# Loads in the order of their need, bias columns from staged weight pieces, and an outer front spread over four steps

## The diff under test

Loads: only the first layer's attention columns come at once, and the rest of them, like the gains, are issued when the first W1 has landed; W2 of layer 0 is asked for after the second group's x and adjacency; the adjacency of each group has its own wait; the separate load of the last W1 is gone. Bias columns: `shift` is done for layer 0 alone; those of layers 1 and 2 are formed from four of the eight staged pieces (`late_shift`, at the end of steps 0 to 3) and added by VectorE at the start of the steps behind them. The split of layer 0's weights is parted into `up` and `down` halves. GpSimd's masks and low halves of steps 1 to 13 wait for the node columns of their step (`si_ready`). `residual2` waits for the first of two GpSimd operations that follow it instead of for the second. At the end of network 0 the front of outer group 0 (labels, label counts `hots`, `largest`, `capped`, `front_scores`, the norm) is placed in steps 43 to 47 rather than behind them, and outer step 0 has the order of the others. The diff, cut to its core:

```diff
-            def load_adj(b):
-
-                for i in range(2):
-                    eng.dma_start(adji[b][:, i, :, :], adj[2 * b + i].rearrange("g i j -> i g j"))\
-                       .then_inc(adj_in[b], 16)
+            def load_adj(g):
+                eng.dma_start(adji[g // 2][:, g % 2, :, :], adj[g].rearrange("g i j -> i g j"))\
+                   .then_inc(adj_in[g // 2] if g else first_adj_in, 16)
...
                           w1[0].rearrange("(k p) h -> p k h", p=128)).then_inc(w_in[0], 16)
-            eng.dma_start(stage[:, 2048:4096].rearrange("p (k d) -> p k d", k=KH),
-                          w2[0].rearrange("(k p) d -> p k d", p=128)).then_inc(w_in[1], 16)
             eng.wait_ge(x_in[0], 16)
             eng.sem_inc(x_ready, 1)
             load_x(1, 1)
             load_adj(1)
+            eng.dma_start(stage[:, 2048:4096].rearrange("p (k d) -> p k d", k=KH),
+                          w2[0].rearrange("(k p) d -> p k d", p=128)).then_inc(w_in[1], 16)
+            load_x(2, 0)
+            for g in range(2, NG_FIRST):
+                load_adj(g)
             for k in range(KD):
                 eng.dma_start(late[:, k, :], w1[1, 128 * k:128 * (k + 1), :]).then_inc(late_in[k], 16)
-            eng.dma_start(last_w1.rearrange("p (k h) -> p k h", k=KD),
-                          w1[2].rearrange("(k p) h -> p k h", p=128)).then_inc(last_in, 16)
             load_late_adj(NG_FIRST)
-            load_x(2, 0)
...
+                piece = g - NG_FIRST
+                if 2 <= piece < PIECES:
                     eng.wait_ge(late_low, piece - 1)
-                    if piece == 2:
-                        eng.wait_ge(shift_ready, 2)
                     eng.dma_start(late[:, piece % 2, :] if piece < 2 * KD else
...
-            for tile, src in ((g1b, g1), (betab, beta1), (junk_b2, b2), (g2b, g2), (beta2b, beta2)):
-                eng.dma_start(tile[:, :, :] if tile is not junk_b2 else tile, src.partition_broadcast(128))\
-                   .then_inc(gain_in, 16)
-            eng.wait_ge(gain_in, 16 * 5)
-
-            eng.tensor_tensor(out=betab[:, :, :], in0=betab[:, :, :], in1=junk_b2, op=ALU.add)\
-               .then_inc(hb_chain, 1)
...
             def gain1(s, l, own):
 
                 if isinstance(s, int) and s == 0:
-                    eng.wait_ge(shift_ready, L)
+                    gains()
+                    eng.wait_ge(hb_chain, 1)
...
             def step(t, own, masks=False, piece=None, ends=False):
+                if masks or piece is not None:
+                    eng.wait_ge(si_ready, t + 3)
...
+            eng.wait_ge(w_in[0], 16)
+            for tile, src in ((g1b, g1), (betab, beta1), (junk_b2, b2), (g2b, g2), (beta2b, beta2)):
+                eng.dma_start(tile[:, :, :] if tile is not junk_b2 else tile, src.partition_broadcast(128))\
+                   .then_inc(gain_in, 16)
...
-                step(t, t % 2, masks=t <= NG - NG_FIRST, piece=t - 1 if t <= PIECES else None)
+                step(t, t % 2, masks=t <= NG - NG_FIRST, piece=t - 2 if 2 <= t < PIECES + 2 else None)
...
-                if t in (STEPS - 5, STEPS - 4):
-                    mark(t - STEPS + 5, t - STEPS + 5)
-                    name_labels(t - STEPS + 5, t - STEPS + 5)
-            outer_step(-1, 1)
+                if t in (LABEL_STEP - 1, LABEL_STEP + 1):
+                    mark((t - LABEL_STEP + 1) // 2, (t - LABEL_STEP + 1) // 2)
+                    name_labels((t - LABEL_STEP + 1) // 2, (t - LABEL_STEP + 1) // 2)
+            enter(STEPS - 3, 1)
+            root(var2_ready, rstd2_ready, ve2, rstd2, STEPS - 2)
+            add_pos(0, r2, fsum, posf, fpos, u2_raw)
+            root3(STEPS - 3)
+            gain2(STEPS - 2, L - 1)
+            outer_root(n2, 0)
+            mark(2, 0)
+            name_labels(2, 0)
...
-            eng.dma_start(aw[:, :, :], attn_w.partition_broadcast(128)).then_inc(cols_in, 16)
+            eng.dma_start(aw[:, 0, :], attn_w[0].partition_broadcast(128)).then_inc(cols_in, 16)
             eng.dma_start(ab[:, :], attn_b.partition_broadcast(128)).then_inc(cols_in, 16)
             for tile, src in ((g1c, g1_down), (beta1c, beta1_down), (b1c, b1_down)):
                 eng.dma_start(tile[:, :, :], src).then_inc(cut_in, 16)
-
-            def first_high_halves():
+            eng.wait_ge(w_in[0], 16)
+            eng.dma_start(aw[:, 1:L, :], attn_w[1:L].partition_broadcast(128)).then_inc(more_cols_in, 16)
+
...
-                if p < KD:
-                    eng.wait_ge(shift_ready, 2)
+                if p < 2 * KD:
+                    eng.wait_ge(shift_ready, p + 2)
...
                     outer_bend(0)
                 if t == STEPS - 2 and m == 4:
                     front_exps(0)
-                if t == STEPS - 1 and m == 3:
+                if t == STEPS - 1 and m == 1:
                     front_probs(0)
+                if t == STEPS - 1 and m == 2:
+                    front_rows(0)
                 if t == STEPS - 1 and m == 4:
-                    front_rows(0)
+                    grown(0, fa(0), fout, rif, fri, ef, fexpd, fsum)
                 if t == STEPS - 1 and m == 5:
-                    front_labels(0)
+                    kept(0, fa(0), rif, posf, fpos, u2_raw)
                 if t == STEPS - 1 and m == 6:
-                    grown(0, fa(0), fout, rif, fri, ef, fexpd, fsum)
+                    outer_bend(1)
                 if t == STEPS - 1 and m == 7:
-                    kept(0, fa(0), rif, posf, fpos, u2_raw)
-                    outer_bend(1)
                     front_exps(1)
 
             def outer_step(i, own):
                 if i == 0:
...
-                if i:
-                    label_counts(i)
+                label_counts(i)
...
+            first_up_halves()
             exps(0)
             pt_copy(0)
-            first_high_halves()
+            first_down_halves()
...
-            def shift(l):
-
-                tile = (stage, late[:, :, :].rearrange("p k h -> p (k h)"), last_w1)[l]
+            def shift():
+
                 eng.wait_ge(cut_in, 16 * 3)
-                for ready in ((w_in[0],), late_in, (last_in,))[l]:
-                    eng.wait_ge(ready, 16)
+                eng.wait_ge(w_in[0], 16)
                 for m in range(KH):
                     for k in range(KD):
-                        ins = eng.matmul(ff[min(l, 1)][:, KH * l + m:KH * l + m + 1], tile[:, H * k + 128 * m:H * k + 128 * (m + 1)],
-                                         beta1c[:, l, k:k + 1], start=(k == 0), stop=(k == KD - 1))
+                        ins = eng.matmul(ff[0][:, m:m + 1], stage[:, H * k + 128 * m:H * k + 128 * (m + 1)],
+                                         beta1c[:, 0, k:k + 1], start=(k == 0), stop=(k == KD - 1))
+                ins.then_inc(shift_ready, 1)
+
+            def late_shift(p):
+
+                l, _, k = piece_place(p)
+                eng.wait_ge(late_in[p % 2], 16 * (p // 2 + 1))
+                eng.wait_ge(htl_done, KD * (p + 2))
+                for m in range(KH):
+                    ins = eng.matmul(agg[0][:, m:m + 1], late[:, k, 128 * m:128 * (m + 1)], beta1c[:, l, k:k + 1],
+                                     start=True, stop=True)
                 ins.then_inc(shift_ready, 1)
 
...
             def set_up(t):
 
+                if t == LABEL_STEP:
+                    eng.wait_ge(const2_ready, 3)
+                    eng.wait_ge(htl_done, KD * (t + 2))
+                    turn_labels(0, 0)
...
             def first_front(t, m):
 
                     eng.wait_ge(const2_ready, 3)
                     eng.wait_ge(pt_copied, STEPS)
                     spread_across(0)
-                if t == STEPS - 1 and m == 3:
+                if t == STEPS - 1 and m == 1:
                     turn_probs(0, vf, ftop, fs(0), fturn, fchain, 1)
-                if t == STEPS - 1 and m == 4:
+                if t == STEPS - 1 and m == 2:
                     eng.wait_ge(htl_done, KD * STEPS)
                     gather_across(0)
+                if t == STEPS - 1 and m == 4:
+                    project(0)
                 if t == STEPS - 1 and m == 5:
-                    turn_labels(0, 0)
-                if t == STEPS - 1 and m == 6:
-                    project(0)
-                if t == STEPS - 1 and m == 7:
+                    eng.wait_ge(fturn_done, 1)
                     spread_across(1)
 
             def step(t, own):
                 l = layer(t) if there(t) else 0
                 before = layer(t - 1) if there(t - 1) else 0
                 if isinstance(t, int) and t == 0:
-                    eng.wait_ge(w_used, KD + 1)
-                    eng.wait_ge(w_split, KD + 1)
+                    eng.wait_ge(w_split, KD)
                 for m in range(KH):
                     up(t, l, own, m)
                     if m == 0:
                         if isinstance(t, int):
                             set_up_read(t)
```

(176 more changed lines are left out.)

8 lines of the change are left out of this document (removed).

## What the kernel has to compute

```python
def layer_norm_shortcut(x, y): return _layernorm(x + y)          # over the last axis, 256 wide

# network 0, L = 3 layers on 64 graphs of 128 nodes, D = 256 (x: 64 x 128 x 256, adj: 64 x 128 x 128)
for l in range(L):
    scores = leaky_relu(x @ attn_w[l, :D] [:, :, None] + x @ attn_w[l, D:] [:, None, :] + attn_b[l], 0.2)
    attn = softmax(where(mask, scores, -inf))
    h = layernorm(x + attn @ x, g1[l], beta1[l])
    x = layernorm(h + gelu(h @ W1[l] + b1[l]) @ W2[l] + b2[l], g2[l], beta2[l])
x = _layernorm(x_in + x)
# network 1: graph attention with Wh = x W, softmax over neighbours, only the 16 largest kept, elu
x = _layernorm(x + elu(top16(softmax(mask(leaky(Wh a1 + (Wh a2)^T)))) @ Wh))
# network 2: out = x + x (w0 + w1)^T + sum over nodes of bias[label], labels are the entries of adj
x = _layernorm(x + network2(x))
# network 3: h = x W^T + b, scores = (h attn) h^T, softmax over neighbours, elu
x = _layernorm(x + elu(softmax(mask((h attn) h^T)) @ h))
```

## Where the time went without the edit

| what | value |
|---|---|
| time, median of 3 runs | 1819.09 us (1818.14 to 1824.03) |
| profiled execution, its own time | 1827.79 us |
| span of the profiled execution | 1825.9 us |
| TensorE matmul busy | 1644.1 us, 90% |
| VectorE busy | 1525.0 us, 84% |
| ScalarE busy | 1276.7 us, 70% |
| GpSimd busy | 926.3 us, 51% |
| span 0 to 80 us: TensorE busy | 36.2 us (0.00, 16.11, 9.98 and 10.16 in four slices of 20 us) |
| span 1310 to 1380 us: TensorE busy | 44.6 us (16.88, 13.66, 14.08) |
| span 180 to 400 us: TensorE busy | 201.85 of 220 us |
| span 1250 to 1310 us: VectorE busy | 47.6 us (25.05, 22.56) |

### Profiler output for the unedited kernel

The page is one execution under the profiler, slowest core; times in us unless marked ns, Lnnn a source line. Parts: engine busy times, 40 slices in busy tenths (PEclk is TensorE's granted clock), DMA queues, the critical chain, the costliest instruction groups (busy, mean ns, idle before and its releaser), DMA issues.

```text
span 1825.9 us, 35130 instructions
## 1 busy us (share of the span) xinstructions
PE 1644.1 (90%) x10748; PEld 1190.4 (65%) x10748; DVE 1525.0 (84%) x4605; ACT 1276.7 (70%) x2753; POOL 926.3 (51%) x650
## 2 busy tenths in 40 slices
PE   3698989999999999999999998998948999999985
PEld 3466666767767776776776665665636777767763
DVE  4488998899888889888889898888868888888872
ACT  2588877877777777777777786776726667677664
POOL 1346655654455554445565664675534445445432
PEclk9799999999999999999999999999979999999997
DMA  8301000010000000000000000000000011010001
GB/s 286 98 24 36 17 23 11 6 35 0 0 0 0 0 0 0 0 0 0 27 29 25 13 24 24 13 24 26 27 6 1 18 36 33 21 36 18 30 24 35
DMA packets 49871, 46.85 MB, mean 26 GB/s; under 512 B 2432, under 2 KB 48176, under 8 KB 49776
## 3 DMA queue, kind: packets, MB, share of 16 engines
q1 hardware_dynamic: 48656, 42.92, 7.6%
q0 software_dynamic: 400, 1.97, 0.3%
q10 hardware_dynamic: 720, 0.81, 0.1%
HBM read 37.29 MB, written 8.39 MB: 25 GB/s over the span
## 4 chain that ended last, share of the span: by engine, by line
PE 53%; DVE 17%; ACT 15%; issue 9%; POOL 4%; DVEq 1%; DMA 1%; ACTq 0%; POOLq 0%
PE bank L981 18%; PE bank L994 16%; DVE junk L1306 4%; PE bank L1088 3%; PE bank L1054 3%; ACT bank L729 3%; ACT gt L727 2%; DVE z L1350 2%; PE bank L1044 2%; DVE gt L1375 2%; PE bank L969 2%; POOL xin L614 2%; PE bank L1064 2%; PE bank L949 2%; ACT z L712 1%
## 5 line engine op out<-in xcount | busy, mean ns | idle before, releaser
L994 PE MATMUL bank<-w2h,gt 128*128 (+1 forms) x3072 | 568.5, 274 | 2.7 <-DVE b1c L1289 2.7
L981 PE MATMUL bank<-ht,w1h 128*128 128x512 f16 x1536 | 463.2, 384 | 63.3 <-DVE gt L1375 62.5
L727 ACT ACTIVATE gt<-bank,b1c 128x512 f16<-128x512 f32 x384 | 262.8, 684 | 263.9 <-PE bank L981 262.9
L994 PE MATMUL bank<-w2l,gt 128*128 (+1 forms) x1536 | 420.2, 274 | 0.0
L1375 DVE TENSOR_TENSOR gt<-bank,gt 128x512 f16<-128x512 f32 x384 | 259.3, 685 | 99.7 <-ACT bank L729 99.5
L994 PEld LDWEIGHTS bank<-w2h,gt 128*128 128x128 f16 x3072 | 301.8, 98 | 58.4 <-DVE b1c L1289 3.1
L479 POOL TENSOR_TENSOR rstd<-ve,half 128x4 f32<-128x4 f32 x96 | 98.0, 1020 | 461.6 <-DVE ve L1340 378.7
L981 PE MATMUL bank<-ht,w1l 128*128 128x512 f16 x768 | 294.1, 383 | 0.0
L981 PEld LDWEIGHTS bank<-ht,w1h 128*128 (+1 forms) x1536 | 147.1, 98 | 177.0 <-issue 39.8
L729 ACT ACTIVATE bank<-bank,b1c 128x512 f32<-128x512 f32 x384 | 251.6, 655 | 0.0
L994 PEld LDWEIGHTS bank<-w2l,gt 128*128 128x128 f16 x1536 | 150.9, 98 | 43.5 <-issue 0.3
(11 more groups left out here) (203 smaller groups left out, 3390.2 us busy)
## 6 DMA issues: line engine op xcount, KB each, us to landing
xs<-in_x SPq DMA_DIRECT2D x16, 512.0 KB, 4.6
xin<-in_x SPq DMA_DIRECT2D x16, 512.0 KB, 3.7
out<-xin SPq DMA_DIRECT2D x16, 512.0 KB, 3.2
adji<-in_adj SPq DMA_DIRECT2D x28, 256.0 KB, 3.7
xin<-in_L_gnn_W SPq DMA_DIRECT2D x8, 512.0 KB, 3.8
gt<-in_L_gnn_W SPq DMA_DIRECT2D x2, 1024.0 KB, 17.8
z<-in_adj SPq DMA_DIRECT2D x4, 256.0 KB, 8.0
hb<-in_L_gnn_W SPq DMA_DIRECT2D x1, 1024.0 KB, 9.2
```

The costliest lines, as they stand in the source:

```text
L727: eng.activation(gt[:, 0, m, :], hid[HID[m]][:, :], ACT.Gelu, scale=1.0 / WS, bias=b1c[:, l, m:m + 1]).then_inc(gh_done, 1)
L981: ins = eng.matmul(hid[HID[m]][:, :], w[:, l, k, m * 128:(m + 1) * 128], ht[own][:, a, k, :], start=(n == 0), stop=(n == 3 * KD - 1))
L994: ins = eng.matmul(pair(ff, g), gt[:, a, k, g * N:(g + 1) * N], w[:, l, k, :], start=(k == 0 and a == 0 and w is w2h and g % 2 == 0), stop ...
```

## Measured

New time over old: 0.9722, so faster.

The changed kernel takes 1774.77 us (median of 4 runs, 1772.73 to 1777.54); the kernel before, run beside it, takes 1821.56 us (4 runs, 1818.14 to 1827.36). The ratio is 0.9722 with a 95% interval of 0.9684 to 0.976: 46.8 us less by the medians.

What follows compares the result with a forecast made beforehand. The prediction took TensorE, busy 92% of the time mid-span, to set the pace, with the change acting at the two ends. It summed 22 + 2 + 6 = 30 us, from 1819 to 1789 us, range 1774 to 1804 us.

Steps and rivals of the forecast that it cites:

- The sign: Whole kernel: faster by over 0.3% with chance 0.95, within 0.3% 0.03, slower 0.02.
- all three places: Start 22 us, GpSimd's masks held back over 12 steps 2 us, end 6 us.
- Holding back GpSimd's masks may give 2 us over 12 steps: GpSimd's masks held back over 12 steps: a possible gain of 2 us.
- The start: Start of the kernel: earlier columns, earlier attention product and shorter waits for bias columns, together about 22 us.
- The second of its three parts: Start: VectorE takes the attention product before the W2 split and next columns, removing 5.5 us or more, counted as 6.
- the third: Start: GpSimd's idling until layer 2's bias columns end and TensorE's 10.8 us of bias work and waiting; 9 us counted.
- the first: Start: first node columns some 7 us earlier, with less data ahead and the bias-load wait moved behind them.
- The end: Handover to the outer steps: label comparisons moved into the last steps, coming back there in part; 6 us counted.
- About even: Steps 0 to 3: two sets of 32 column products (3.6 us each) go, four sets of 8 return with VectorE round trips.

Runs made afterwards that it cites:

- the hold alone: Kernel before with only the waits of GpSimd's masks and low halves for the node columns added: 1808.98 us against 1830.36 us, ratio 0.988.
- all five kernels that have the moved front: Changed kernel 1774.77 us, and it without GpSimd's hold 1795.26, with late second residual 1774.84, old load order 1775.22, old outer step 0 order 1791.08 us.

## Afterwards

### Why the prediction was wrong

The forecast was 30 us less, and the kernel took 46.8 us less. The sign was right and all three places were named. By the two traces (spans 1825.9 and 1770.9 us) the main cause of the measured outcome is threefold. The start won 24.5 us, counted to GpSimd's gain operation of step 2. Steps 2 to 13 won 14.7 us, because GpSimd's masks and low halves now wait for VectorE's node columns (x times the attention weights) instead of running beside them and stretching them. And about 12 us were won where network 0 hands over to the outer steps, because TensorE takes the label count and the middle product of outer step 0 earlier.

- **"Holding back GpSimd's masks may give 2 us over 12 steps" is the step that failed: the term was too small by a factor of 7 to 8.** With the hold alone put into the kernel before, the stretch from step 2 to 13 took 277.24 us instead of 293.20 us, 16.0 us less, and the kernel 1808.98 us against 1830.36 us; the changed kernel without the hold takes 20.5 us more. The prediction gave no working for its 2 us. Its premise was that TensorE, busy 92% of the time in the middle of the span, sets the pace there, and that the change acts at the two ends. The 92% was read in steps that still had something to win; later in the same kernel the share is 99%, and with the change the steps 2 to 13 come close to it (274.50 of 278.49 us). Windows of the kernel before, each with its length and then TensorE's busy time:

```profile
180.00:400.00 220.00, 201.85 (x1388) 142.97 (x1386) 198.56 (x516) 168.85 (x329) 121.04 (x70) 1.00 0.07 22
430.00:870.00 440.00, 436.82 (x2996) 309.56 (x2995) 392.07 (x1094) 329.83 (x661) 225.51 (x125) 1.00 0.00 0
```

  Nor did it look at the operation beside GpSimd's: a column with two SBUF inputs takes 0.41 us alone, and 1.18 and 2.34 us while GpSimd's mask (1.16 us) and low half (2.32 us) run. The columns head VectorE's list for the step, and what follows feeds TensorE. The delay stands in the profile as busy time of VectorE, not as idle time: VectorE is busy 264.84 us in this stretch of the kernel before and 240.88 us with the hold, and the page gives the column group 0.0 us of idle time ahead of it. The Trainium skill, page "SBUF — State Buffer", section "Who interferes with whom", says that a VectorE instruction with two SBUF inputs contends with a GpSimd instruction that reads SBUF, and that the port pair the two share is locked for one of them; the trace agrees, with 2.34 us beside 2.32 us, and the attention product, which reads one operand from PSUM, kept 1.66 us for four beside the same work.
- **The start, forecast at 22 us, was right in size: 21.2 us by the gain of step 1, 24.5 us by that of step 2.** The second of its three parts was smaller than thought, the third larger, and the reason given for the first was half wrong. The columns start 8.4 us earlier (7 forecast), but not because less data lies ahead: with the loads issued in the old order they started at 8.04 us all the same, and the kernel took 1775.22 us against 1774.77 us. It was the wait for a small bias load, moved behind the columns. VectorE takes the first attention product 11.8 us earlier, 3.4 us more than the columns (6 forecast). The rest, for which 9 us were forecast from the removed bias columns of layers 1 and 2, brings GpSimd's first gain from 64.33 to 38.88 us and takes TensorE's 7.18 us wait down to 1.08 us; it was not taken apart further by a run, so that its cause is argued from the traces.
- **The end, forecast at 6 us from the moved label comparisons, gained 12 us, and not by them.** This is the second step that failed, by its mechanism. The new order of outer step 0, alone in the kernel before, gave 12.5 us in the trace (ratio 0.9935, 0.9907 to 0.9964): the label count and the middle product fill the 5.6 us in which TensorE waited for the next group's probabilities, and all that hangs on the middle product starts earlier. The forecast named that wait but gave the gain to the comparisons. With the comparisons early and the old order kept, the kernel took 1791.08 us. Moving them and the rest of the front brings nothing net. In all five kernels that have the moved front the way from the gain of step 47 to the first features of the outer steps is shorter, 46.5 us instead of 50.8 us, but the way from the gain of step 34 to that of step 47 is longer, 370.9 to 374.6 us instead of 366.0 to 366.2 us. In the changed kernel 4.1 us of this are lost between the gains of steps 45 and 46, where eight comparisons take 5.06 us beside GpSimd's gain operations and TensorE then waits 3.60 us for VectorE. The next four took 6.96 us; four beside small GpSimd operations, on 128x4 elements, take 0.91 us. VectorE and GpSimd in the changed kernel there:

```profile
1189.00 5.06 DVE L1500 TENSOR_SCALAR mask<-w1l 128x512 bf16<-128x512 bf16 x8
...
1247.50 6.96 DVE L1500 TENSOR_SCALAR mask<-w1l 128x512 bf16<-128x512 bf16 x4
...
1326.80 0.91 DVE L1500 TENSOR_SCALAR mask<-w1l 128x512 bf16<-128x512 bf16 x4
```

```profile
1187.97 2.37 POOL L485 TENSOR_TENSOR hb<-z,g1b 128x1024 f32<-128x1024 f32 x1
1190.42 2.48 POOL L488 TENSOR_TENSOR hb<-hb,betab 128x1024 f32<-128x1024 f32 x1
...
1247.06 2.35 POOL L495 TENSOR_TENSOR xs<-z,g2b 128x1024 f32<-128x1024 f32 x1 [1.76 <-DVE z L1460]
1249.49 2.47 POOL L498 TENSOR_TENSOR xs<-xs,beta2b 128x1024 f32<-128x1024 f32 x1
1251.93 2.38 POOL L485 TENSOR_TENSOR hb<-z,g1b 128x1024 f32<-128x1024 f32 x1
```

  The collision could be seen in the prediction's own numbers: in the kernel before ten comparisons took 2.1 us and the other two 2.2 us, and the two ran beside a GpSimd operation of 2.35 us. Chain of waits, then GpSimd:

```profile
1322.17 2.18 DVE mask L1468 x2
...
1324.68 2.10 DVE mask L1468 x10
```

```profile
1322.26 2.35 POOL L614 TENSOR_TENSOR aw<-aw,w2l 128x1024 f32<-128x1024 f32 x1 [1.17 <-DVE aw L1526]
```

- **"About even" for the bias columns that come back in steps 0 to 3 fits the traces:** with the hold alone the stretch from step 2 to 13 takes 277.24 us, with the whole change 278.49 us. No run isolates it.
- **Left open:** 3.7 us of the 55.0 us lie in the last outer steps, whose instructions the diff leaves alone. The last 48.9 us of before are 44.9 us after. In the first 15 us of this TensorE was busy 10.85 and 10.81 us at a granted clock of 0.91 and 1.00, in the next 15 us the clock was 0.84 and 0.94 (its levels are 1.00, 2.4 GHz, and 0.50, 1.2 GHz). No run isolates what set it. That the medians differ by 46.8 us and the two profiled spans by 55.0 us is the spread of before between runs (1818 to 1837 us over all of them), the cause of which was not located.

### What to carry to other kernels

Before pricing a change to GpSimd's schedule, look at which VectorE operations run beside it and compare their times with the same operations elsewhere: beside a GpSimd operation of 2.32 us a VectorE operation with two SBUF inputs went from 0.41 us to 2.34 us here, and the difference is counted as busy time. Two lines that moved up to 3.5 us of GpSimd work per step to a stretch where VectorE reads PSUM were worth 16 us by themselves in that stretch. Before calling an engine the limit of a stretch, compare its busy share with the best that it reaches elsewhere in the same kernel: 92% and 99% here. And where an engine waits at the head of its list while later entries are ready, try changing the order first: here that gave 12.5 us, and making the awaited work earlier gave nothing net.

### What the runs showed of the hardware

- The label comparisons show the same collision in another kind of operation than the columns: a bf16 comparison of VectorE with one SBUF input took 0.91 us for four beside small GpSimd operations and 6.96 us beside three GpSimd operations of 2.35 to 2.47 us. The same section of the Trainium skill's page "SBUF — State Buffer" counts such operations among those that can take the shared ports in a faster mode; the 6.96 us agree with that, but no run here shows which mode the comparison ran in.
- The changed kernel still has the collision at the end of network 0: three of network 1's columns, again with two SBUF inputs, took 2.20, 2.56 and 1.96 us from 1214.23 us on, beside GpSimd operations of 2.35 to 2.53 us.
- The order in which the first loads were issued made 2.65 us at GpSimd's first gain operation and nothing measurable in the time (1775.22 against 1774.77 us).
